# Masked attention with residual and norm: both maxima and the attention of the preceding block ahead of a block's scores, and the last row sums added up by TensorE

## The chip, the core and the metric

One NeuronCore of a Trainium2 chip runs the whole program. The metric is the time of one execution on the device in microseconds (us). The engines are TensorE (PE, its weight loads are shown apart as PEld), VectorE (DVE), ScalarE (ACT), GpSimd (POOL) and SyncE (SP, which issues the transfers). Each has its own queue and works through it in order; the kernel makes them wait for each other with semaphores that it places by hand.

## The reference, cut to what matters

```python
# x: (8, 1024, 256) f32, adj: (8, 1024, 1024) bool, four weights 256 x 256, bo: 256
q, k, v = split_heads(x @ Wq), split_heads(x @ Wk), split_heads(x @ Wv)    # 4 heads of 64
sim = einsum('bhid,bhjd->bhij', q, k) * 64 ** -0.5
sim = where(adj[:, None], sim, -finfo.max)
attn = softmax(sim, axis=-1)
out = einsum('bhij,bhjd->bhid', attn, v)
out = out.transpose(0, 2, 1, 3).reshape(8, 1024, 256) @ Wo + bo
y = x + out
return (y - mean(y)) / sqrt(var(y) + 1e-5)                                  # over the last axis
```

## The kernel before, in words

**Phases and blocks.** A batch has two phases `pp`, one for each pair of heads, so there are 16 phases `s`. A phase has eight blocks `n`. Blocks 0 to 3 work on the first half of the 512 + 512 queries, blocks 4 to 7 on the second; a block takes 256 keys, as two tiles `a` of 128 keys, for both heads of the pair. Scores are held transposed, keys on the partitions and queries along the row.

**The steps of a block on TensorE.** `("s", (n, a))` is `scores`: for each of the two heads three products of split operands (L373) and one that subtracts the row maximum (L379), each 64 rows deep, so that the two heads' matmuls run side by side in the two halves of the array. `("max", (n, a))` is `maxima` (L408): plain scores, not transposed, for the row maxima of a later half; it too is 64 rows deep. `("att", n - 1)` is `attend` of the block before (L391): probabilities times values, 128 rows deep and 64 columns wide, the two heads again side by side. Then come steps that differ from block to block (`extra` and `after`): a projection (`prj`, L425), the values (`v`, L434), the output projection (`o`, L450), the row sums (`l`, L442, in blocks 1 and 5) and the transposed maxima (`mt`, L415, in blocks 3 and 7), all 128 rows deep.

**The other engines.** VectorE takes the scores as they come: `mask` (L556) for each bank of scores, `maxima` (L573) for each bank of maxima. It also normalises the attention output (`normalise`, L600), adds the residual (L606) and takes statistics. ScalarE makes the probabilities, `exp` (L728), copies projections (L739, L747), values (L754) and row sums (L761), converts masks (L719), and takes logarithm and exponential for a reciprocal (L731, L733). GpSimd adds a block's probabilities into `psums` (`sum_block`, L877 for the first block of a half, L882 for the others), refines the reciprocals (L852 to L857) and splits projections (L868).

**What sets the order.** `phase_order` returns a list of steps for each block, and TensorE, VectorE and ScalarE all walk through the same list, each doing its own part of a step. GpSimd takes the blocks one by one: `sum_block` first, then the block's other work.

```python
        if n % 4 == 3:
            order += [("max", (n, 0)), ("max", (n, 1)), ("s", (n, 0)), ("s", (n, 1))]
        else:
            order += [("max", (n, 0)), ("s", (n, 0)), ("s", (n, 1)), ("max", (n, 1))]
        order += [("att", n - 1)] if n else [("att_before", 7)]
```

**Banks.** Six PSUM banks go round in a ring (`BankRing`), two for a `s` or `max` step and one for `prj`, `mt`, `v`, `o` or `l`. `take` makes TensorE wait until the bank's former content has been read: by `exp` for scores, by the reduction for maxima, by ScalarE's second copy for a projection. A step that is left out in the first or last phases still moves the ring on (`skip`). The output of `attend` has two banks of its own.

**Probabilities.** `probs` has four buffers, one for each block, two tiles in each. `exp` of block n waits until block n - 4 has been attended to and summed (L724, L725).

**The waits of attention.** `attend_tile` waits for the probabilities of its tile (L388). At the first block of a half it also waits for `normalise` of the same half of the phase before (L385), which reads what it overwrites.

**The end of the program.** In the last phase there are no maxima from block 4 on and no projections. GpSimd sums blocks 4 and 5 of it, VectorE adds block 6 (`sum_block(6)`, L564, after its masks of block 7), and TensorE itself adds block 7 on top of `psums` while it makes the row sums (L528 to L536). From these row sums hang the last reciprocals, the last output projections, the residual, the statistics and the store.

Of the kernel before, what the change touches and what calls it, by code (L numbers as in the profile page):

```python
# [9 lines left out]
ALU = mybir.AluOpType  # L10
# [4 lines left out]
HALF = 512  # L15
# [11 lines left out]
def phase_order(pp, first=False, last=False):  # L27

    extra = {
        0: {0: [("prj", (0, 2))], 1: [("o", 0)], 2: [("v", 3)], 3: [("prj", (1, 2))], 4: [("o", 1)], 5: [("o", 2)],
            6: [("prj", (2, 2)), ("conv", 0)], 7: [("prj", (3, 2))]},
        1: {0: [("prj", (0, 2)), ("dev", 0)], 1: [("o", 3)], 2: [("prj", (1, 2)), ("conv", 1)], 3: [("prj", (2, 2)), ("scale", 0)],
            4: [("prj", (3, 2)), ("scale", 2), ("dev", 1)], 5: [("v", 0), ("conv", 2)], 6: [("v", 1), ("scale", 4)],
            7: [("v", 2), ("scale", 6), ("conv", 3)]},
    }[pp]
    after = {0: {0: [("norm", 0)], 4: [("norm", 1)], 5: [("st", 0)], 6: [("st", 1)], 7: [("agg", 0)]},
             1: {0: [("norm", 0)], 1: [("st", 2)], 2: [("st", 3)], 4: [("norm", 1), ("agg", 1)]}}[pp]  # L40
    if first:

        extra = {0: [("v", 1), ("conv", 3)], 1: [("v", 2)], 2: [("v", 3)], 3: [("prj", (0, 2))], 4: [("prj", (1, 2))],
                 6: [("prj", (2, 2)), ("conv", 0)], 7: [("prj", (3, 2))]}
        after = {}
    if last:

        extra = {0: {1: [("o", 0)], 2: [("v", 3)], 4: [("o", 1)], 5: [("o", 2)], 6: [("o", 3)], 7: [("dev", 0)]},
                 1: {2: [("dev", 1), ("scale", 0)], 3: [("scale", 2)], 4: [("scale", 4)], 5: [("scale", 6)]}}[pp]
        after = {0: {0: [("norm", 0)], 4: [("norm", 1)], 5: [("st", 0)], 6: [("st", 1), ("agg", 0)], 7: [("st", 2)]},  # L50
                 1: {0: [("norm", 0)], 1: [("st", 3), ("agg", 1)], 4: [("norm", 1)]}}[pp]
    blocks = []
    for n in range(8):
        order = [("mt", 0)] if first and n == 0 else []
        if n % 4 == 3:
            order += [("max", (n, 0)), ("max", (n, 1)), ("s", (n, 0)), ("s", (n, 1))]
        else:
            order += [("max", (n, 0)), ("s", (n, 0)), ("s", (n, 1)), ("max", (n, 1))]
        order += [("att", n - 1)] if n else [("att_before", 7)]
        if n % 4 == 3:  # L60
            order.append(("mt", n // 4 + 1))
        order += after.get(n, [])
        if n % 4 == 1:
            order.append(("l", 0 if n > 4 else 1))
        blocks.append(order + extra.get(n, []))
    return blocks
# [51 lines left out]
def masked_attention_residual_norm(nc, xt, x, adj, adjt, wq, wk, wv, wo, bo, out):  # L118
    B, N, D = x.shape
    H = 4  # L120
    DH = D // H
    PAIRS = H // 2
    T = N // P
    KT = D // P
    SCALE = DH ** -0.5
    RING = 4
# [10 lines left out]
    with ExitStack() as ctx:  # L137
# [66 lines left out]
        def n_unit(s, n, a, h):  # L204
            return s * 32 + (4 * n + 2 * a + h + 1)
# [7 lines left out]
        def n_half(s, f):  # L213
            return s * 2 + (f + 1)

        def n_sum(s, n):
            return s * 14 + (n // 4) * 7 + (n % 4) * 2 + 1
# [135 lines left out]
        def _(pe):  # L353
            ring = BankRing(all_banks)

            def take(kind, idx, b, pp):
                banks = []
                for bank, before in ring.take(kind, idx, b, pp):
                    if before is not None:
                        pe.wait_ge(*bank_free(*before))  # L360
                    banks.append(bank)
                return banks
# [152 lines left out]
            drive(body)  # L515


            end = 2 * B - 1
            pe.wait_ge(S["n_done"], n_half(end, 0))
            bank, = take("o", 0, B, 0)  # L520
            output(0, bank)
            banks = [take("l", 1, B, 0)[0], take("l", 1, B, 0)[0]]
            attend_tile(end, T - 1, 0)
            pe.wait_ge(S["sum_done"], n_sum(end, T - 2))
            for c in range(2):
                qs = slice(c * HALF // 2, (c + 1) * HALF // 2)
                for h in range(2):
                    nc.tensor.matmul(banks[c][h * DH:(h + 1) * DH, 0:HALF // 2], ones[:], psums[:, h, 1, qs], start=True, stop=False)  # L528
                for h in range(2):
                    nc.tensor.matmul(banks[c][h * DH:(h + 1) * DH, 0:HALF // 2], ones[:], probs[(T - 1) % RING][:, h, 0, qs],  # L530
                                     start=False, stop=False)
            pe.wait_ge(S["p_ready"], n_unit(end, T - 1, 1, 1))
            for c in range(2):
                qs = slice(c * HALF // 2, (c + 1) * HALF // 2)
                for h in range(2):
                    last = nc.tensor.matmul(banks[c][h * DH:(h + 1) * DH, 0:HALF // 2], ones[:], probs[(T - 1) % RING][:, h, 1, qs],  # L536
                                            start=False, stop=True)
                last.then_inc(S["l_full"], 1)
            attend_tile(end, T - 1, 1).then_inc(S["pv_done"], 1)
# [7 lines left out]
        def _(dve):  # L547
            ring = BankRing(all_banks)

            def mask(s, n, a, banks):  # L550
# [3 lines left out]
                for h in range(2):  # L554
                    dve.wait_ge(S["st_full"], n_unit(s, n, a, h))
                    nc.vector.scalar_tensor_tensor(out=banks[h][:], in0=mask_t[:, j, f * HALF:(f + 1) * HALF], scalar=-1.0, in1=banks[h][:],  # L556
                                                   op0=ALU.add, op1=ALU.add).then_inc(S["masked"], 1)

            def sum_block(n):

                for a in range(2):
                    dve.wait_ge(S["p_ready"], n_unit(2 * B - 1, n, a, 1))
                    dve.wait_ge(S["sum_done"], n_sum(2 * B - 1, n - 1) + a)
                    nc.vector.tensor_tensor(out=psums[:, :, 1], in0=psums[:, :, 1], in1=probs[n % RING][:, :, a],  # L564
                                            op=ALU.add).then_inc(S["sum_done"], 1)

            def maxima(s, i, a, banks):
                if a == 0:
# [69 lines left out]
            def body(b, par, first, last):  # L638
                for pp in range(2):
                    s = b * 2 + pp  # L640
                    for kind, idx in steps_of(b, pp):
                        if not present(kind, idx, pp, first, last):
                            ring.skip(kind)
                            continue
                        banks = [bank for bank, _ in ring.take(kind, idx, b, pp)] if kind in BANKS_OF else []
                        if kind == "s":
                            if last and pp == 1 and idx == (7, 0):
                                normalise(s, 0)
                            mask(s, *idx, banks)
                            if last and pp == 1 and idx == (7, 1):  # L650
                                sum_block(6)
                        elif kind == "max":
                            maxima(*max_of(s, idx[0]), idx[1], banks)
                        elif kind == "mt":
                            rows(s, idx, banks[0])
                        elif kind == "norm":
                            normalise(s - 1, idx)
                        elif kind == "o":
                            residual(b - 1, idx, banks[0])
                        elif kind == "st":  # L660
                            statistics(b - 1, idx)
                        elif kind == "agg":
                            aggregate(b - 1, slice(idx * T // 2, (idx + 1) * T // 2))
# [173 lines left out]
        def _(pool):  # L837
# [73 lines left out]
            def body(b, par, first, last):  # L911
                for pp in range(2):
                    s = b * 2 + pp
                    for n, block in enumerate(blocks_of(b, pp)):
                        if (pp, n) == (1, 0 if last else 2) and not first:
                            deviation(b - 1, 0)
                        if (pp, n) == (1, 3 if last else 5) and not first:
                            deviation(b - 1, 1)
                        if not (last and pp == 1 and n > 5):
                            sum_block(s, n)  # L920
                        for kind, idx in block:
                            if kind == "prj" and present(kind, idx, pp, first, last):
                                low_part(s + idx[1], idx[0])
                        if n == 0 and s > 0:
                            exact_reciprocal(s - 1, 1)
                        if n == 4:
                            exact_reciprocal(s, 0)
                        if (pp, n) == (0, 3) and not first:
                            add_bias(b - 1, 1)
                        if (pp, n) == (1, 7):  # L930
                            add_bias(b, 0)
                if last:
                    add_bias(b, 1)
# [35 lines left out]
```

## Time and profile before

| | |
|---|---|
| three runs | 899.29, 899.40 and 900.45 us, median 899.40 us |
| the profiled execution | 899.79 us, of which the profile's span is 897.4 us |
| TensorE's mean granted clock | 0.993 of full speed |
| PE, DVE, ACT, POOL busy | 859.7, 751.9, 533.2, 774.3 us |
| chain of work that ended last | PE 88%, DVE 4%, POOL 3%, ACT 2%, issue 2% |

The span runs from the first to the last instruction of the program. Busy time of PE counts matmuls from their start to a modelled end, and these overlap; so the starts of successive groups tell more about TensorE than the durations. "x8" counts instructions: a matmul in full f32 is issued as two.

### The profile page before, as it was taken

What the parts mean: (1) busy time and instruction counts of PE and PEld (TensorE: products, weight loads), DVE (VectorE), ACT (ScalarE), POOL (GpSimd) and SP (SyncE); (2) the same over time, 40 slices, a digit from 0 to 9 for tenths busy, and PEclk for the clock granted to TensorE, in tenths of its full rate; (3) what the DMA queues carried; (4) which work ended last, traced back from release to release, by engine and by line L of the source; (5) the groups of instructions that cost most, each with busy time, mean ns of one, the idle gap of its engine ahead of it and who ended that gap; (6) DMA issues with size and microseconds to landing.
All of it is one profiled execution on the core that took longest, in us unless ns stands there. A gap on an engine that the chain in (4) does not pass through costs nothing.

```text
span 897.4 us, 15613 instructions
## 1 busy us (share of the span) xinstructions
PE 859.7 (96%) x5414; PEld 433.4 (48%) x5414; DVE 751.9 (84%) x1846; ACT 533.2 (59%) x895; POOL 774.3 (86%) x512
## 2 busy tenths in 40 slices
PE   8999999999999999999999999999999999999865
PEld 3544455445454445444455445445455445554432
DVE  5788878988888978888888988888878988899955
ACT  5656664557645676466764667555774557644542
POOL 3569998889998899988998989988989889998891
PEclk9999999999999999999999999999999999999997
DMA  6101030001500024000330003300042001200021
GB/s 194 60 24 37 12 118 24 13 2 42 158 25 12 2 71 129 25 12 1 107 95 24 13 1 124 101 1 12 25 134 66 12 1 57 86 1 1 24 71 47
DMA packets 40540, 44.11 MB, mean 49 GB/s; under 512 B 1936, under 2 KB 36368, under 8 KB 40464
## 3 DMA queue, kind: packets, MB, share of 16 engines
q1 hardware_dynamic: 39920, 42.87, 15.0%
q8 instruction: 44, 0.72, 0.3%
q10 hardware_dynamic: 544, 0.26, 0.1%
q14 instruction: 32, 0.26, 0.1%
HBM read 34.73 MB, written 8.39 MB: 48 GB/s over the span
## 4 chain that ended last, share of the span: by engine, by line
PE 88%; DVE 4%; POOL 3%; ACT 2%; issue 2%; POOLq 0%; DVEq 0%; ACTq 0%
PE ot_ps L391 24%; PE ps L373 20%; PE ps L425 12%; PE ps L408 9%; PE ps L434 6%; PE ps L379 6%; PE ps L450 5%; PE ps L442 3%; POOL psums L882 2%; DVE ps L573 2%; DVE ps L556 1%; DVE psums L564 1%; PE ps L415 1%; ACT probs L728 0%; PE ps L490 0%
## 5 line engine op out<-in xcount | busy, mean ns | idle before, releaser
L882 POOL TENSOR_TENSOR psums<-psums,probs 128x1024 f32<-128x1024 f32 x188 | 446.9, 2377 | 24.6 <-ACT probs L728 5.6
L728 ACT ACTIVATE probs<-ps 128x512 f32<-128x512 f32 x512 | 292.7, 597 | 222.6 <-DVE ps L556 222.1
L573 DVE CUSTOM_DVE_ANT_0 ps<-ps,mask_n 128x512 f32<-128x512 f32 x512 | 342.2, 717 | 90.9 <-PE ps L408 82.8
L556 DVE SCALAR_TENSOR_TENSOR ps<-mask_t,ps 128x512 f32<-128x512 uint8 x512 | 321.1, 696 | 7.3 <-PE ps L379 7.1
L391 PE MATMUL ot_ps<-probs,v_sb 128*64 128x512 f32 x1024 | 248.1, 605 | 0.0
L373 PE MATMUL ps<-staged 64*128 64x512 f32 x1536 | 231.6, 403 | 14.2 <-DVE mx L573 8.8
L373 PEld LDWEIGHTS ps<-staged 64*128 64x128 f32 x1536 | 145.1, 185 | 67.1 <-DVE mx L573 29.3
L408 PE MATMUL ps<-staged 64*128 64x512 f32 x512 | 115.5, 460 | 3.1 <-ACT staged L739 1.5
L391 PEld LDWEIGHTS ot_ps<-probs,v_sb 128*64 128x64 f32 x1024 | 62.2, 136 | 113.4 <-issue 113.2
L379 PE MATMUL ps<-mrow,sel 64*128 64x512 f32 x512 | 106.0, 393 | 0.0
L408 PEld LDWEIGHTS ps<-staged 64*128 64x128 f32 x512 | 48.4, 184 | 98.3 <-issue 49.6
L868 POOL TENSOR_TENSOR staged<-plain,staged 128x512 fp32r<-128x512 f32 x64 | 82.2, 1284 | 15.5 <-ACT plain L747 15.4
L852 POOL TENSOR_TENSOR sums<-sums,rsum 128x512 f32<-128x512 f32 (+1 forms) x32 | 40.9, 1277 | 55.6 <-ACT rsum L733 55.5
L877 POOL TENSOR_TENSOR psums<-probs 128x1024 f32<-128x1024 f32 x32 | 76.0, 2375 | 4.1 <-ACT probs L728 4.1
L739 ACT ACTIVATE staged<-ps 128x512 fp32r<-128x512 f32 x64 | 38.3, 599 | 67.5 <-PE ps L425 67.5
L573 DVE DVE_READ_ACCUMULATOR2_ANT mx<- 128x1 f32 x512 | 72.9, 142 | 0.0
L434 PE MATMUL ps<-wv,xt_sb 128*64 128x256 f32 x512 | 60.7, 379 | 0.6 <-ACT probs L728 0.6
L719 ACT ACTIVATE mask_n<-adj_u 128x2048 bf16<-128x2048 uint8 x32 | 61.1, 1910 | 0.0
L450 PE MATMUL ps<-wo,ot 128*64 128x256 f32 x512 | 60.5, 379 | 0.0
L425 PE MATMUL ps<-xt_sb,wq 128*64 128x512 f32 x256 | 60.5, 593 | 0.0
L425 PE MATMUL ps<-xt_sb,wk 128*64 128x512 f32 x256 | 60.5, 593 | 0.0
L379 PEld LDWEIGHTS ps<-mrow,sel 64*128 64x128 f32 x512 | 52.2, 184 | 7.2
(68 smaller groups left out, 596.9 us busy)
## 6 DMA issues: line engine op xcount, KB each, us to landing
adj_u<-in_adj_dram SPq DMA_DIRECT2D x32, 256.0 KB, 4.3
mask_t<-in_adjt_dram SPq DMA_DIRECT2D x32, 256.0 KB, 4.2
y<-in_x_dram SPq DMA_DIRECT2D x16, 512.0 KB, 3.8
xt_sb<-in_xt_dram SPq DMA_DIRECT2D x15, 512.0 KB, 3.6
out_dram<-y SPq DMA_DIRECT2D x15, 512.0 KB, 2.9
xt_sb<-in_xt_dram SPq DMA_DIRECT2D x2, 256.0 KB, 3.4
out_dram<-y SPq DMA_DIRECT2D x2, 256.0 KB, 3.0
wv<-in_wv_dram SPq DMA_DIRECT2D x1, 256.0 KB, 6.3
```

What stands on the lines that cost most here:

```text
L373: nc.tensor.matmul(banks[h][:], keys[own, js], queries[own, fs], start=keys is hi[r][1] and queries is hi[r][0], stop=False)
L379: nc.tensor.matmul(banks[h][:], sel[own], mrow[own], start=False, stop=True).then_inc(S["st_full"], 1)
L391: last = nc.tensor.matmul(ot_ps[h * DH:(h + 1) * DH, f], v_sb[:, j, c:c + DH], probs[n % RING][:, h, a], start=(j == 0), stop=(j == T - 1))
L408: nc.tensor.matmul(banks[h][:], hi[r][0][own, i * P:(i + 1) * P], hi[r][1][own, a * HALF:(a + 1) * HALF], start=True, stop=True).then_inc( ...
L425: last = nc.tensor.matmul(bank[half], w_sb[which][:, kt, pp * P + half.start:pp * P + half.stop], xt_sb[:, kt, f * HALF:(f + 1) * HALF], s ...
L434: last = nc.tensor.matmul(bank[half, t * D:(t + 1) * D], xt_sb[:, kt, j * P + half.start:j * P + half.stop], w_sb[2][:, kt, :], start=(kt ...
L450: last = nc.tensor.matmul(bank[half, t * D:(t + 1) * D], ot[:, kt, i * P + half.start:i * P + half.stop], w_sb[3][:, kt, :], start=(kt == ...
L556: nc.vector.scalar_tensor_tensor(out=banks[h][:], in0=mask_t[:, j, f * HALF:(f + 1) * HALF], scalar=-1.0, in1=banks[h][:], op0=ALU.add, op ...
L573: nc.vector.tensor_tensor_reduce(out=banks[h][:], in0=banks[h][:], in1=mask_n[:, i, a * HALF:(a + 1) * HALF], scale=1.0, scalar=-3.0e38, o ...
L728: nc.scalar.activation(probs[n % RING][:, h, a], banks[h][:], ACT.Exp, scale=SCALE * BIG).then_inc(S["p_ready"], 1)
L868: nc.gpsimd.tensor_tensor(out=lo[s % 3][which][:, fs], in0=plain[:, which, fs], in1=hi[s % 3][which][:, fs].bitcast(F32), op=ALU.subtract) ...
L882: nc.gpsimd.tensor_tensor(out=psums[:, :, f], in0=psums[:, :, f], in1=both[:, :, a], op=ALU.add).then_inc(S["sum_done"], 1)
```

## The change

Every block now has one order: both steps of maxima, the attention of the preceding block, both steps of scores, then the rest. Before, three blocks of four had the two steps of scores between the two of maxima and attention behind them all, and the fourth had maxima, scores, attention.

At the end of the program VectorE's `sum_block(6)` goes, and GpSimd's `sum_block(5)` of the last phase too. TensorE adds the probabilities of blocks 5, 6 and 7 itself: it multiplies all six tiles by `ones`, and `psums` (which now holds block 4 alone) as well, into the two banks of the row sums. Four of the tiles come ahead of the output projection `output(0, first)`, which stood at the head of this stretch before. GpSimd's `add_bias` of the last batch's first half moves from block 7 to block 5 of the last phase.

```diff
     blocks = []
     for n in range(8):
         order = [("mt", 0)] if first and n == 0 else []
-        if n % 4 == 3:
-            order += [("max", (n, 0)), ("max", (n, 1)), ("s", (n, 0)), ("s", (n, 1))]
-        else:
-            order += [("max", (n, 0)), ("s", (n, 0)), ("s", (n, 1)), ("max", (n, 1))]
-        order += [("att", n - 1)] if n else [("att_before", 7)]
+        attention = [("att", n - 1)] if n else [("att_before", 7)]
+        order += [("max", (n, 0)), ("max", (n, 1))] + attention + [("s", (n, 0)), ("s", (n, 1))]
...
             end = 2 * B - 1
-            pe.wait_ge(S["n_done"], n_half(end, 0))
-            bank, = take("o", 0, B, 0)
-            output(0, bank)
+            first, = take("o", 0, B, 0)
             banks = [take("l", 1, B, 0)[0], take("l", 1, B, 0)[0]]
-            attend_tile(end, T - 1, 0)
-            pe.wait_ge(S["sum_done"], n_sum(end, T - 2))
-            for c in range(2):
-                qs = slice(c * HALF // 2, (c + 1) * HALF // 2)
-                for h in range(2):
-                    nc.tensor.matmul(banks[c][h * DH:(h + 1) * DH, 0:HALF // 2], ones[:], psums[:, h, 1, qs], start=True, stop=False)
-                for h in range(2):
-                    nc.tensor.matmul(banks[c][h * DH:(h + 1) * DH, 0:HALF // 2], ones[:], probs[(T - 1) % RING][:, h, 0, qs],
-                                     start=False, stop=False)
+            parts = [probs[n % RING][:, :, a] for n in (5, 6, 7) for a in range(2)]
+            for n, part in enumerate(parts[:5] + [psums[:, :, 1]]):
+                if n == 4:
+                    pe.wait_ge(S["n_done"], n_half(end, 0))
+                    output(0, first)
+                    attend_tile(end, T - 1, 0)
+                if n == 5:
+                    pe.wait_ge(S["sum_done"], n_sum(end, 4))
+                for c in range(2):
+                    for h in range(2):
+                        nc.tensor.matmul(banks[c][h * DH:(h + 1) * DH, 0:HALF // 2], ones[:], part[:, h, c * HALF // 2:(c + 1) * HALF // 2],
+                                         start=n == 0, stop=False)
             pe.wait_ge(S["p_ready"], n_unit(end, T - 1, 1, 1))
...
-            def sum_block(n):
-
-                for a in range(2):
-                    dve.wait_ge(S["p_ready"], n_unit(2 * B - 1, n, a, 1))
-                    dve.wait_ge(S["sum_done"], n_sum(2 * B - 1, n - 1) + a)
-                    nc.vector.tensor_tensor(out=psums[:, :, 1], in0=psums[:, :, 1], in1=probs[n % RING][:, :, a],
-                                            op=ALU.add).then_inc(S["sum_done"], 1)
...
                             mask(s, *idx, banks)
-                            if last and pp == 1 and idx == (7, 1):
-                                sum_block(6)
...
-                        if not (last and pp == 1 and n > 5):
+                        if not (last and pp == 1 and n > 4):
                             sum_block(s, n)
...
-                        if (pp, n) == (1, 7):
+                        if (pp, n) == (1, 5 if last else 7):
                             add_bias(b, 0)
```

## Rows read from the trace of the kernel before

**Rows 1.** The page: busy us (share of the span) and instructions of each engine.

```profile
PE 859.7 (96%) x5414; PEld 433.4 (48%) x5414; DVE 751.9 (84%) x1846; ACT 533.2 (59%) x895; POOL 774.3 (86%) x512
```

**Rows 2.** Waits in the whole span: us in total, times, longest.

```profile
PEld ps L373 <- DVE mx L573: 29.3, 53, 1.0
```

**Rows 3.** Timeline, PE: start us, us, instructions [idle before]; ends of the long stretch.

```profile
50.62 0.50 PE L408 MATMUL ps<-staged 64*128 64x512 f32 x2
...
773.18 0.50 PE L408 MATMUL ps<-staged 64*128 64x512 f32 x2
```

**Rows 4.** Timeline, PE: blocks 3, 4 and 5 of one phase.

```profile
416.34 0.73 PE L408 MATMUL ps<-staged 64*128 64x512 f32 x4
417.69 0.97 PE L373 MATMUL ps<-staged 64*128 64x512 f32 x6 [0.61 <-DVE mx L573]
...
421.53 0.39 PE L415 MATMUL ps<-ident,m 128*64 128x128 f32 x4
421.75 1.89 PE L425 MATMUL ps<-xt_sb,wk 128*64 128x512 f32 x8
423.56 0.50 PE L408 MATMUL ps<-staged 64*128 64x512 f32 x2
423.90 0.86 PE L373 MATMUL ps<-staged 64*128 64x512 f32 x6
424.59 0.40 PE L379 MATMUL ps<-mrow,sel 64*128 64x512 f32 x2
...
425.91 0.44 PE L408 MATMUL ps<-staged 64*128 64x512 f32 x2
426.28 1.94 PE L391 MATMUL ot_ps<-probs,v_sb 128*64 128x512 f32 x8
428.05 1.89 PE L425 MATMUL ps<-xt_sb,wq 128*64 128x512 f32 x8
429.86 0.50 PE L408 MATMUL ps<-staged 64*128 64x512 f32 x2
...
434.35 1.03 PE L442 MATMUL ps<-psums,ones 128*64 128x512 f32 x4
435.20 1.90 PE L434 MATMUL ps<-wv,xt_sb 128*64 128x256 f32 x16
437.03 0.50 PE L408 MATMUL ps<-staged 64*128 64x512 f32 x2
```

**Rows 5.** Timeline, PE: the last phase from its first row sums to block 7.

```profile
858.16 1.08 PE L442 MATMUL ps<-psums,ones 128*64 128x512 f32 x4 [2.44 <-POOL psums L882]
...
861.24 1.94 PE L391 MATMUL ot_ps<-probs,v_sb 128*64 128x512 f32 x8
863.11 0.97 PE L373 MATMUL ps<-staged 64*128 64x512 f32 x6
863.92 0.39 PE L379 MATMUL ps<-mrow,sel 64*128 64x512 f32 x2
...
865.17 1.94 PE L391 MATMUL ot_ps<-probs,v_sb 128*64 128x512 f32 x8
866.94 1.90 PE L450 MATMUL ps<-wo,ot 128*64 128x256 f32 x16
```

**Rows 6.** Timeline, all engines: from a block's scores to its probabilities.

```profile
848.04 0.43 PE L379 MATMUL ps<-mrow,sel 64*128 64x512 f32 x2
...
848.47 2.49 DVE L556 SCALAR_TENSOR_TENSOR ps<-mask_t,ps 128x512 f32<-128x512 uint8 x4 [0.74 <-PE ps L379]
...
849.28 2.31 ACT L728 ACTIVATE probs<-ps 128x512 f32<-128x512 f32 x4 [0.53 <-DVE ps L556]
```

**Rows 7.** Timeline, DVE and PE: the last row sums.

```profile
869.98 6.55 DVE L564 TENSOR_TENSOR psums<-psums,probs 128x1024 f32<-128x1024 f32 x2 [1.71 <-POOL psums L882]
...
876.59 1.12 PE L528 MATMUL ps<-psums,ones 128*64 128x256 f32 x4 [6.89 <-DVE psums L564]
...
880.06 1.75 PE L536 MATMUL ps<-probs,ones 128*64 128x256 f32 x8
```

**Rows 8.** Timeline, POOL: the sum of block 3 of the phase of rows 4.

```profile
426.98 4.89 POOL L882 TENSOR_TENSOR psums<-psums,probs 128x1024 f32<-128x1024 f32 x2
```

More of the change, by code:

```diff
@@ L535, in _ @@
                 for h in range(2):
-                    last = nc.tensor.matmul(banks[c][h * DH:(h + 1) * DH, 0:HALF // 2], ones[:], probs[(T - 1) % RING][:, h, 1, qs],
+                    last = nc.tensor.matmul(banks[c][h * DH:(h + 1) * DH, 0:HALF // 2], ones[:], parts[5][:, h, qs],
                                             start=False, stop=True)
```

## The prediction, made before the changed kernel ran

> **What bounds the kernel now.** I read the page first: TensorE is busy for 96% of the span, the next engines for 86 and 84% [rows 1]. Then the timeline of PE, and there the starts of successive groups, since busy time hides both short waits and slow starts. Last came the waits, the end of the program on all engines, and how long a block's scores take to become probabilities.
>
> Between 50.62 us (block 4 of the first phase) and 773.18 us (the first block of the last batch) 108 blocks pass in 722.56 us, 6.69 us a block [rows 3]. Inside, TensorE is almost never idle. What it does wait for is small and often: 29.3 us in total are put down to the reductions of maxima in front of L373's weight loads [rows 2], and block 3 shows one such wait of 0.61 us at its first scores [rows 4]. The bank that is awaited there was a projection's, which ScalarE copies twice, or one of scores or maxima. So the long stretch is set by what TensorE issues, plus short waits for banks.
>
> The last phase is different. Its row sums of the first half wait 2.44 us for GpSimd [rows 5], and those of the second wait 6.89 us for VectorE's sum of block 6, which takes 6.55 us [rows 7].
>
> **The change, part by part: the order.** It adds no matmul in the long stretch, and it changes what stands next to what. Maxima and scores are 64 rows deep; attention and the steps at a block's end are 128 deep. Before, a block is one run of 64-row matmuls, then one of 128-row ones: one round trip. After, it is maxima (64), attention (128), scores (64), the rest (128): two round trips. In block 3 it was one as well.
>
> What a switch costs stands in the starts. A pair of 512-column f32 matmuls takes 0.43 us (two pairs of row sums, 434.35 to 435.20), and a pair in the 64-row form 0.23 (three pairs, 423.90 to 424.59). Attention followed by a projection takes 1.77 us (426.28 to 428.05): four pairs are 1.72, and 0.05 is the entry. Attention followed by scores takes 1.87 (861.24 to 863.11): the exit costs another 0.10. Eight pairs of scores should take 1.85 at 0.23; between two attentions they take 2.06 (863.11 to 865.17), so 0.21 for coming in and going out [rows 4, 5]. Block 7 of the last phase is in fact the new order without maxima, and nothing in it waits. One more round trip is therefore 0.10 + 0.21 + 0.05 = 0.36 us.
>
> The new block, if nothing waits, is: first maxima to second 0.34 (423.56 to 423.90), second maxima to attention 0.37 (425.91 to 426.28), attention 1.87, scores 2.06, and the rest 0.05 + 1.82 (a projection takes 1.81, 428.05 to 429.86, the values 1.83, 435.20 to 437.03) [rows 4, 5]. The sum is 6.51. Of four blocks one has row sums as well (0.85) and one the transposed maxima (0.22, 421.53 to 421.75), so four blocks take 27.11 us, against 4 x 6.69 = 26.76 before. Block by block: block 3 took 7.22 and will take 6.73; block 4 took 6.30 and will take 6.51; block 5 took 7.17 and will take 7.36 [rows 4]. The order takes the waits of block 3 away and charges the other three.
>
> Put the other way, the old waits were 6.69 - (6.51 - 0.36) - (0.85 + 0.22) / 4 = 0.27 us a block, and the switches cost 0.36. The difference, 0.087 us a block, makes 9.4 us over the 108 blocks. For four blocks ahead of them and eight behind I choose the same rate, 120 in all: **+10.4 us**.
>
> Are the waits really gone? From the first scores' L379 to the end of four exponentials is 849.28 + 2.31 - 848.04 = 3.55 us [rows 6]. In the new block the first L379 starts 0.34 + 0.37 + 1.87 + 0.81 = 3.39 us in (0.81 from 863.11 to 863.92, rows 5), so the masks run from 3.82 to 6.31 and the exponentials end at 6.94. The next attention wants its first tile at 6.51 + 0.71 = 7.22 and its second at 8.1; they are ready at 5.8 and 6.94. Banks: maxima take those of the scores of the block before, exponentiated at 5.2 to 6.94, at 6.51 and 6.85 (in the ring's order the one that is freed last goes to the scores, at 9.1); scores take a projection's at 9.1, copied by about 8.1; the second scores take those of the maxima, reduced long before. I see no wait, and bound them from below by nothing and from above by half of the old ones, 0.13 a block or 16 us.
>
> What is queued behind is late instead. Row sums come at about the same place, but ScalarE's copy of them stands behind the exponentials of the same block: before it could start 434.35 + 1.03 - 429.86 = 5.5 us into the block, now 6.94, so 1.4 later. GpSimd's reciprocal and its three sums for the next half hang on that copy. In the long stretch the sum of block 3 ends at 431.87, and TensorE wants it at 434.35: a margin of 2.5 [rows 4, 8], of which 1.4 goes, so it costs nothing. In the last phase GpSimd is the bound and there is no margin: the wait of 2.44 us grows, and the first row sums come 1.4 us later, at 859.56 [rows 5].
>
> **The end.** From there: row sums 0.85, attention of block 5 1.72 + 0.10, scores of block 6 at 862.23. Their exponentials end at 862.23 + 0.81 + 3.55 = 866.6. Attention of block 6 stands right behind these scores and waits for the second tile until then, a wait that the old order did not have; with 0.86 + 0.10 for that half, block 7's scores start at 867.6, against 863.11 before. They end at 869.7; the second bank of the row sums is free when the first exponential is through, at 868.4 + 1.24 + 0.58 = 870.2 (849.28 - 848.04, and a quarter of 2.31, rows 6). Then four tiles with `ones` at 0.87 each (876.59 to 880.06 holds four such groups, rows 7), 3.47 us, the output projection 1.71, half an attention 0.86, two more tiles 1.73: the last tile starts at 878.0. Before, it starts at 880.06 [rows 7]. VectorE's 6.55 us and 6.89 of idle TensorE go, and come back as 2 us: **-2.1 us**. It is at best -5.3 (866.94 + 1.71 + 0.86 and six tiles, if nothing slips) and at worst 0. GpSimd's moved `add_bias` lies in time that its dropped sum leaves free, ahead of the last reciprocal; uncovered it would be some 2.5 us.
>
> The sum is +10.4 - 2.1 = +8.3 us. The profiled execution, 899.79 us, would become 908.1, and the median of 899.40 becomes **907.7**.
>
> **The rivals.** (A) is this forecast, 904 to 911.
>
> (B) New waits beside the switches. The tightest spot: in blocks 1 and 5 attention overwrites what `normalise` reads, and this now stands behind the masks of the block before, ready at 6.31 + 0.68 = 7.0 against 7.22. VectorE has residuals and statistics in the same place. Half a microsecond there in 30 blocks, or 0.07 in each of 120, is another 8 us: 916. For it speaks that VectorE is 84% busy [rows 1], and now idles in each block until the scores come. GpSimd would decide if the copies came 2.5 us later, not 1.4.
>
> (C) The other side: the switches cost less than the waits removed. With x for a round trip the time is 899.4 + 120 (x - 0.27) - 2.1, so it is faster from x below 0.27; at half price (0.18) 886.5, with free switches 864.9. For it: the weight loads of the next form might be hidden, the more so where the array is kept fed. Against it: the 0.10 and 0.21 stand in a stretch in which TensorE waits for nothing [rows 5].
>
> The Trainium skill bears on this rival: "TensorE: Matmul & The Clock Gate", section "Step-by-step: what each phase is for", says that weight loads are pulled ahead of running matmuls when the row groups do not conflict or the load goes to the background buffer. By that alone the second round trip is hidden, and the sum would come out at (C)'s 864.9. Against that stands "TensorEngine Tiling (Array Packing)", "Key Properties": a change of tiling mode drains the engine. The trace agrees with the second, with its 0.36 us for a round trip.
>
> (D) No difference: the rate is half of mine (+5) and the end gives all its 5.3 back.
>
> **How the numbers follow.** (A) 0.55, (B) 0.25, (C) 0.12, (D) 0.08. A measurement of this kernel tells 0.2%, 1.8 us, from no change. Faster than 897.6 takes most of (C), 0.10; within it lie (D) and the tips of (A) and (C), 0.08 in all; slower is the rest, 0.82. The range runs from 899, which leaves (C) out, to 916, which leaves out half of (B)'s upper part. The likeliest case alone is 904 to 911.
>
> **What would show it.** In the changed profile: four blocks of the middle take 27.1 us; attention to scores 1.87, scores to the next step 2.06, block 3 near 6.7; no waits for L573 in front of L373; the first row sums of the last phase with a longer wait on GpSimd; no L564, and the last tile some 2 us earlier relative to them. Wrong would be: a middle under 26.7 us for four blocks (then the switch is cheap), or waits of attention for `normalise` or probabilities (then B).

## The result, and the profile after

The changed kernel takes 909.50 us (median of four runs, 908.07 to 909.84) where the kernel before takes 899.86 in the same comparison: a ratio of 1.0104, 95% interval 1.0087 to 1.0122. It is slower by 9.6 us; 8.3 were forecast. The profiled execution took 909.46 us, its span is 907.7.

TensorE is still the busiest engine, as in [rows 1]:

```profile
PE 881.6 (97%) x5446; PEld 412.9 (45%) x5446; DVE 758.9 (84%) x1844; ACT 524.7 (58%) x895; POOL 767.6 (85%) x510
```

The long stretch of [rows 3] now runs from 52.16 to 780.43 us, 728.27 us for the same 108 blocks. In the window view (us, then busy us and instructions of PE, PEld, DVE, ACT and POOL, the granted clock, the share and rate of the transfers) TensorE is idle for only 1.4 us of it, where it was idle for 10.6 us of the stretch before:

```profile
52.16:780.43 728.27, 726.84 (x4499) 336.06 (x4498) 631.16 (x1524) 439.34 (x749) 652.92 (x421) 1.00 0.14 46
```

The waits of the scores' weight loads that [rows 2] puts at 29.3 us are gone, down to the 1.4 us of the last line here. The weight loads of maxima wait longer for ScalarE's exponentials, 41.7 us and not 27.0, and those of attention now for `normalise`; but in the long stretch all this leaves TensorE idle for no more than the 1.4 us above:

```profile
PEld ps L404 <- ACT probs L716: 41.7, 73, 1.4
...
PEld ot_ps L387 <- DVE ot L590: 14.3, 30, 2.7
...
PEld ps L369 <- DVE mx L563: 1.4, 2, 0.8
```

And these are blocks 4 and 5 of the phase of [rows 4], on PE. Lines have moved: L404 is maxima, L387 attention, L369 and L375 scores, L421 a projection, L438 row sums, L430 values.

```profile
429.15 0.80 PE L404 MATMUL ps<-staged 64*128 64x512 f32 x4
429.88 1.94 PE L387 MATMUL ot_ps<-probs,v_sb 128*64 128x512 f32 x8
431.75 0.96 PE L369 MATMUL ps<-staged 64*128 64x512 f32 x6
432.54 0.40 PE L375 MATMUL ps<-mrow,sel 64*128 64x512 f32 x2
...
433.80 1.94 PE L421 MATMUL ps<-xt_sb,wq 128*64 128x512 f32 x8
435.66 0.73 PE L404 MATMUL ps<-staged 64*128 64x512 f32 x4
436.32 1.94 PE L387 MATMUL ot_ps<-probs,v_sb 128*64 128x512 f32 x8
438.19 0.97 PE L369 MATMUL ps<-staged 64*128 64x512 f32 x6
...
440.26 1.08 PE L438 MATMUL ps<-psums,ones 128*64 128x512 f32 x4
441.17 1.90 PE L430 MATMUL ps<-wv,xt_sb 128*64 128x256 f32 x16
443.00 0.73 PE L404 MATMUL ps<-staged 64*128 64x512 f32 x4
```

Block 4 takes 6.51 us (6.30 before) and block 5 takes 7.34 (7.17). Attention to scores is 1.87, scores to the next step 2.05 to 2.07, and no row has an idle time behind it. Block 3, which took 7.22 in [rows 4], takes 6.68.

Where the time went can be read from landmarks that both traces have, all starts on PE: the transposed maxima of block 3 in the first phase (A) and of block 7 in the phase ahead of the last batch (B), those of block 7 in the last batch's first phase (C), the last phase's row sums of its first half (D), and the last tile with `ones` (E). Stretches in us, for these two kernels and for those of the experiments:

```
                start-A   A-B      per 4 blocks   B-C     C-D     D-E     E-end   span
before           48.59    722.55   26.76          52.01   35.02   21.89   17.36   897.4
after            50.07    728.26   26.97          53.34   39.52   19.90   16.64   907.7
order_only       50.24    728.09   26.97          53.34   39.56   22.98   17.53   911.7
end_only         49.51    722.41   26.76          52.03   34.99   18.07   16.63   893.6
last_old         50.47    728.23   26.97          53.33   36.14   18.06   16.61   902.8
norm_early       50.51    728.23   26.97          52.69   37.55   20.98   16.64   906.6
more_switches    50.91    763.27   28.27          55.45   37.13   18.41   16.61   941.8
block3_end       48.68    711.00   26.33          51.59   35.84   19.26   16.64   883.0
mt_late          49.75    703.64   26.06          50.41   34.98   17.47   16.66   872.9
one_trip         54.15    861.60   31.91          57.69   33.52   25.04   16.65   1048.7
```

In mt_late the transposed maxima of A and B stand at the end of their block and those of C do not, so its first column holds, and its B-C lacks, some 1.7 us of a block's work.

Of the 10.3 us by which the span grows, 5.7 lie in A to B, 1.3 in B to C and 4.5 in C to D; D to E and the tail give back 2.0 and 0.7. The first column grows by 1.5 us; it holds 0.5 us by which the first transposed maxima start later (26.12 against 25.66 us), ahead of anything that changed.

### The profile page after: what moved, and what is told of

It reads as the page before. It is cut to its first block, busy times and chain, and to the rows that moved or that the text cites. A ratio compares the mean times of both kernels' runs of the same rounds, so it can differ in the third digit from the quotient of the medians.

```text
span 907.7 us, 15668 instructions
## 1 busy us (share of the span) xinstructions
PE 881.6 (97%) x5446; PEld 412.9 (45%) x5446; DVE 758.9 (84%) x1844; ACT 524.7 (58%) x895; POOL 767.6 (85%) x510
## 4 chain that ended last, share of the span: by engine, by line
PE 92%; ACT 4%; DVE 2%; issue 1%; POOL 0%; ACTq 0%; DVEq 0%; POOLq 0%
PE ot_ps L387 26%; PE ps L369 21%; PE ps L421 13%; PE ps L404 9%; PE ps L375 6%; PE ps L430 6%; PE ps L446 5%; ACT probs L716 3%; PE ps L438 3%; DVE ps L554 1%; PE ps L411 1%; PE ps L528 1%; DVE ps L563 0%; PE ps L486 0%; ACT y L763 0%
## 5 line engine op out<-in xcount | busy, mean ns | idle before, releaser
L870 POOL TENSOR_TENSOR psums<-psums,probs 128x1024 f32<-128x1024 f32 x186 | 441.6, 2374 | 25.1 <-ACT probs L716 6.1
L563 DVE CUSTOM_DVE_ANT_0 ps<-ps,mask_n 128x512 f32<-128x512 f32 x512 | 338.0, 723 | 48.7 <-PE ps L404 37.9
L387 PE MATMUL ot_ps<-probs,v_sb 128*64 128x512 f32 x1024 | 251.6, 611 | 5.7 <-ACT probs L716 5.4
L369 PE MATMUL ps<-staged 64*128 64x512 f32 x1536 | 234.2, 409 | 0.1
L369 PEld LDWEIGHTS ps<-staged 64*128 64x128 f32 x1536 | 134.8, 185 | 127.4 <-issue 103.7
L387 PEld LDWEIGHTS ot_ps<-probs,v_sb 128*64 128x64 f32 x1024 | 62.5, 137 | 122.7 <-issue 92.5
L404 PE MATMUL ps<-staged 64*128 64x512 f32 x512 | 99.2, 453 | 8.7 <-ACT probs L716 6.1
L375 PE MATMUL ps<-mrow,sel 64*128 64x512 f32 x512 | 102.3, 393 | 0.0
L404 PEld LDWEIGHTS ps<-staged 64*128 64x128 f32 x512 | 42.5, 184 | 90.7 <-issue 43.7
L421 PE MATMUL ps<-xt_sb,wq 128*64 128x512 f32 x256 | 61.6, 602 | 0.0
L430 PE MATMUL ps<-wv,xt_sb 128*64 128x256 f32 x512 | 61.6, 382 | 0.0
L707 ACT ACTIVATE mask_n<-adj_u 128x2048 bf16<-128x2048 uint8 x32 | 61.3, 1915 | 0.0
L421 PE MATMUL ps<-xt_sb,wk 128*64 128x512 f32 x256 | 61.3, 599 | 0.0
L375 PEld LDWEIGHTS ps<-mrow,sel 64*128 64x128 f32 x512 | 48.6, 184 | 11.0
L446 PEld LDWEIGHTS ps<-wo,ot 128*64 128x64 f32 x512 | 36.8, 137 | 28.6 <-issue 15.3
```

The costliest lines, as they stand in the source:

```text
L369: nc.tensor.matmul(banks[h][:], keys[own, js], queries[own, fs], start=keys is hi[r][1] and queries is hi[r][0], stop=False)
L375: nc.tensor.matmul(banks[h][:], sel[own], mrow[own], start=False, stop=True).then_inc(S["st_full"], 1)
L387: last = nc.tensor.matmul(ot_ps[h * DH:(h + 1) * DH, f], v_sb[:, j, c:c + DH], probs[n % RING][:, h, a], start=(j == 0), stop=(j == T - 1))
L404: nc.tensor.matmul(banks[h][:], hi[r][0][own, i * P:(i + 1) * P], hi[r][1][own, a * HALF:(a + 1) * HALF], start=True, stop=True).then_inc( ...
L421: last = nc.tensor.matmul(bank[half], w_sb[which][:, kt, pp * P + half.start:pp * P + half.stop], xt_sb[:, kt, f * HALF:(f + 1) * HALF], s ...
L430: last = nc.tensor.matmul(bank[half, t * D:(t + 1) * D], xt_sb[:, kt, j * P + half.start:j * P + half.stop], w_sb[2][:, kt, :], start=(kt ...
```

## The experiments

Each kernel was timed in three rounds against the kernel before; a ratio is to that kernel, with its 95% interval.

**order_only and end_only: the two parts by themselves.** The first has the new `phase_order` and the old end of the program, the second the reverse.

> The new order of the blocks with the old end of the program. If the order is what costs (the theory of the prediction: one more round trip of tiling for each block, less the waits it removes, and a later last phase), the trace of the changed kernel gives +1.1 us up to block 4, +5.7 in the long stretch, +2.1 and +3.7 in the two phases of the last batch, 12.6 in all, and the old end hangs on GpSimd's chain from the first row sums as before: 912.5 us. Rival: the order is about neutral and the new end is what lost time: 900 us, within 2.

> The old order with the new end (TensorE adds blocks 5, 6 and 7 itself). The prediction's way: scores of block 7 start at 863.1 us as before, TensorE waits for a bank of the row sums until about 868.4, then 3.5 us of sums, 1.7 of output projection, 0.9 of attention and 1.7 of sums bring the last tile to 876.2 instead of 880.1, so 895 to 896 us. Rival: the output projection and the seven sums fill what VectorE's sum took, no gain: 899 to 900. Rival with the whole idle time of 6.9 us won: 892.5.

order_only took 912.15 us, 1.0148 (1.0133 to 1.0164); end_only 895.04 us, 0.9957 (0.9942 to 0.9971). In the table order_only agrees with after up to D, and end_only with before up to D, within 0.2 us from A on. The order is what costs, and the new end is a gain in either order: 4.5 us from D on with the old order, 4.0 with the new. In end_only TensorE's rows at the end of the program show what the new end is made of:

```profile
869.24 3.62 PE L531 MATMUL ps<-probs,ones 128*64 128x256 f32 x32
872.69 1.90 PE L449 MATMUL ps<-wo,ot 128*64 128x256 f32 x16
874.42 1.03 PE L390 MATMUL ot_ps<-probs,v_sb 128*64 128x512 f32 x4
875.27 1.03 PE L531 MATMUL ps<-probs,ones 128*64 128x256 f32 x8
876.14 1.03 PE L531 MATMUL ps<-psums,ones 128*64 128x256 f32 x8
877.00 1.03 PE L537 MATMUL ps<-probs,ones 128*64 128x256 f32 x8
```

Four tiles take 3.45 us, the output projection 1.73, half an attention 0.85, two tiles 1.73, and none of them waits.

**more_switches: one round trip more, and nothing else.** The changed kernel, with attention's second tile between the two steps of scores.

```diff
-        attention = [("att", n - 1)] if n else [("att_before", 7)]
-        order += [("max", (n, 0)), ("max", (n, 1))] + attention + [("s", (n, 0)), ("s", (n, 1))]
+        attention = [[("att", (n - 1, a))] if n else [("att_before", (7, a))] for a in range(2)]
+        order += [("max", (n, 0)), ("max", (n, 1))] + attention[0] + [("s", (n, 0))] + attention[1] + [("s", (n, 1))]
```

> The changed kernel with the attention's two tiles parted: the second one stands between the two steps of scores, which adds one more round trip between 128-row and 64-row matmuls to every block and no work. By the price of a switch read from the starts (exit 0.10, scores in and out 0.20, entry 0.05) this is 0.35 us for each of 127 blocks, +44 us: 953 us, within 4. Rival: a switch costs nothing by itself and the changed order lost its time to something else: 909.5 us, within 3.

944.07 us, 1.0505 (1.0488 to 1.0523). A block on PE (L405 maxima, L387 attention, L369 the scores' first products; its row sums and output projection are left out here):

```profile
426.13 0.73 PE L405 MATMUL ps<-staged 64*128 64x512 f32 x4
426.80 1.08 PE L387 MATMUL ot_ps<-probs,v_sb 128*64 128x512 f32 x4
427.81 0.97 PE L369 MATMUL ps<-staged 64*128 64x512 f32 x6
...
428.94 1.08 PE L387 MATMUL ot_ps<-probs,v_sb 128*64 128x512 f32 x4
429.95 0.96 PE L369 MATMUL ps<-staged 64*128 64x512 f32 x6
...
433.81 0.50 PE L405 MATMUL ps<-staged 64*128 64x512 f32 x2
```

From the first maxima at 426.13 to the next at 433.81 are 7.68 us, against 7.33 for such a block after: 0.35 for a round trip with no wait in it. Over A to B it is 35.0 us in 108 blocks, 0.32 each: blocks 0 and 4 grow by only 0.26 on the mean, as a wait for a bank that after has there (the part on the long stretch, below) is gone, and the others by 0.34 to 0.35. I had expected 953 us within 4, so 9 are missing: nearly 3 in these blocks, and most of the others in the last phase, which gets shorter (C to E 55.5 against 59.4). The granted clock is 1.00 all through it, while after has two stretches near half of that. The rival, that switches are free, is out.

**last_old: the old order in the last phase alone.**

> The changed kernel with the old order in the last phase alone. If the last phase lost its 3.7 us up to the first row sums, and some 2 us behind them, to attention standing right behind the scores it needs (and to the lower clock after such waits), both come back: 904 us, within 1.5. Rival: the last phase is late only because the phases before it left it late: 909 us.

904.07 us, 1.0059 (1.0044 to 1.0074). C to D shrinks from 39.52 to 36.14 and D to E from 19.90 to 18.06, 5.2 us together; the whole span is 4.9 shorter. That is as expected. The new order does its worst where TensorE has little else to do.

**norm_early: is it `normalise` that attention waits for there?** In the changed kernel VectorE's `normalise` of blocks 0 and 4 was moved from behind the masks to ahead of them.

> The changed kernel with VectorE's normalise in blocks 0 and 4 moved ahead of the masks, behind the reductions of the maxima. In the changed kernel attention of blocks 0 and 4 starts 0.05 us after normalise ends in the last batch (at 787.4, 842.2 and 865.6 us) and 0.20 to 0.29 us after it everywhere else. If normalise, standing behind the masks, is what attention waits for in the last phase, and the low clock behind these waits comes of them (theory: new waits decide there), the last batch wins 1.1 us at the third place, some 0.5 at each of the others and 1.3 of clock: 906.5 us, within 1; the long stretch stays. Rival: the exponentials come as late as normalise and set the start: 909 us.

908.26 us, 1.0094 (1.0077 to 1.0111): 1.2 us better by the medians, where 3 were expected, and the intervals of the two ratios overlap, so the trace must speak. Attention had three places in the last batch where it started 0.05 us after `normalise`.

- The first, 787.5 us of after: its wait of 0.56 us is gone, and B to C is 0.65 shorter.
- The second, 842.2 us: nothing is won. Attention starts 2.41 us after the block's first maxima, against 2.40, for the masks and exponentials now stand behind `normalise`, and the second maxima wait 1.58 us for these, not 0.94.
- The third, 865.7 us: attention starts 1.57 us after the last matmuls of the scores, not 2.63.

C to D is 2.0 us shorter, but 1.35 of this is another thing: the attention at 834.1 us takes 1.87 us to the next scores and not 3.22, at a granted clock of 1.00 instead of 0.57. It stands ahead of the first `normalise` of the phase, and no run shows that the move brought this about. D to E is 1.1 longer: the row sums (L440) now wait for GpSimd, and the attention behind them (L389) takes 3.5 us to the next scores, where 1.87 is usual:

```profile
868.97 1.19 PE L440 MATMUL ps<-psums,ones 128*64 128x512 f32 x4 [2.02 <-POOL psums L872]
869.88 3.58 PE L389 MATMUL ot_ps<-probs,v_sb 128*64 128x512 f32 x8
```

So `normalise` set the start of attention in the first and third places, at a price of some 0.6 and 1.1 us. The gain at the third place went into the wait for GpSimd.

**block3_end: the new order only where the old one waits.** The new end, the new order in blocks 3 and 7, the old one elsewhere.

> The old order with the new end, and the new order in blocks 3 and 7 of each phase alone. There the old order waits most: these blocks take 7.02 to 7.22 us before and 6.68 after, while the others take 6.16 to 6.36 before and 6.46 to 6.51 after. If the gain and the loss belong to the single blocks (theory), each of 27 or 28 pairs of such blocks gives back 0.34 to 0.54, 12 us in all: 895.0 - 12 = 883 us, within 3. Rival: the second round trip in one block makes the neighbours wait or shifts the waits for banks into blocks 0 and 4: 892 to 896 us.

884.65 us, 0.9835 (0.982 to 0.985), within what was expected. Four blocks take 26.33 us, 0.42 less than in end_only. Gain and loss do belong to the single blocks; so the changed kernel had taken a gain of some 11 us in blocks 3 and 7 and paid about 17 for it in the others.

**mt_late: no added switch and no such wait.** The new end and the old order; in blocks 3 and 7, but for the last batch, the old order of the other blocks, and the transposed maxima behind the projection or values. The edit is against the changed kernel.

```diff
-        order += [("max", (n, 0)), ("max", (n, 1))] + attention + [("s", (n, 0)), ("s", (n, 1))]
-        if n % 4 == 3:
+        if n % 4 == 3 and last:
+            order += [("max", (n, 0)), ("max", (n, 1)), ("s", (n, 0)), ("s", (n, 1))] + attention
+        else:
+            order += [("max", (n, 0)), ("s", (n, 0)), ("s", (n, 1)), ("max", (n, 1))] + attention
+        if n % 4 == 3 and last:
             order.append(("mt", n // 4 + 1))
...
+        if n % 4 == 3 and not last:
+            order.append(("mt", n // 4 + 1))
```

> The old order with the new end; blocks 3 and 7 get the order of the others (maxima, scores, scores, maxima, attention), with the transposed maxima behind the projection or values, except in the last batch. No round trip is added and the waits of blocks 3 and 7 should go: they would take 6.15 + 0.22 and some 0.15 of the usual waits, 6.5 us, against 7.02 to 7.22. 26 to 28 pairs of them at 0.5 to 0.7 each: 895.0 - 17 = 878 us, within 3. Rival: VectorE's reductions of the second maxima and the row of maxima for block 4 come too late there, a new wait of 0.5 us or more: 890 to 895 us.

874.85 us, 0.9727 (0.9712 to 0.9741), faster than both kernels and 0.15 us below the range expected. 20.2 us of it are against end_only, which has the same end; the new end is the rest. TensorE is idle for 0.2 us of the long stretch. Block 3 on PE, the same block as the first of [rows 4] (L410 maxima, L375 scores, L393 attention, L427 projection, L417 transposed maxima):

```profile
406.65 0.50 PE L410 MATMUL ps<-staged 64*128 64x512 f32 x2
406.99 0.86 PE L375 MATMUL ps<-staged 64*128 64x512 f32 x6
...
408.00 0.97 PE L375 MATMUL ps<-staged 64*128 64x512 f32 x6
...
409.01 0.42 PE L410 MATMUL ps<-staged 64*128 64x512 f32 x2
409.36 1.94 PE L393 MATMUL ot_ps<-probs,v_sb 128*64 128x512 f32 x8
411.13 1.89 PE L427 MATMUL ps<-xt_sb,wk 128*64 128x512 f32 x8
412.85 0.39 PE L417 MATMUL ps<-ident,m 128*64 128x128 f32 x4
413.17 0.51 PE L410 MATMUL ps<-staged 64*128 64x512 f32 x2
```

It takes 6.52 us: 7.22 before, 6.68 after. VectorE has the row maxima at 412.55, 0.3 us ahead of the transposed maxima, so the new wait that the rival named does not come about, and blocks 0 and 4 take 6.23 us where most took 6.30 before.

**one_trip: what the added round trip buys.** The changed kernel with the rest of each block between attention and the scores, so that the scores meet the following block's maxima.

```diff
-        order += [("max", (n, 0)), ("max", (n, 1))] + attention + [("s", (n, 0)), ("s", (n, 1))]
+        rest = list(after.get(n, []))
+        if n % 4 == 1:
+            rest.append(("l", 0 if n > 4 else 1))
+        order += [("max", (n, 0)), ("max", (n, 1))] + attention + rest + extra.get(n, []) + [("s", (n, 0)), ("s", (n, 1))]
...
-        order += after.get(n, [])
-        if n % 4 == 1:
-            order.append(("l", 0 if n > 4 else 1))
-        blocks.append(order + extra.get(n, []))
+        blocks.append(order)
```

> The changed kernel with the rest of a block (projection, values, output, row sums) straight behind attention, ahead of the scores, so that the scores stand next to the following block's maxima: the added round trip is gone again, except where the transposed maxima still follow the scores. Theory: the round trip buys the time in which scores become probabilities. Without the rest between scores and attention, attention wants its first tile 1.7 us after the first scores' last matmuls and finds it at 2.4, and maxima wait for the same exponentials as banks: some 1.0 us of waits for 0.36 saved, +0.5 us in each of 90 to 120 blocks: 955 to 970 us. Rival: switches are the whole cost and the latency is hidden by VectorE being ahead: 909.5 - 32 = 878 us.

1052.40 us, 1.1705 (1.1686 to 1.1725). The direction is the theory's, the size is more than twice what I expected: four blocks take 31.91 us, 1.2 us more for each block than after. The waits are where they were expected, at the second maxima, whose bank is that of the first scores just ahead of them:

```profile
448.11 0.85 PE L369 MATMUL ps<-staged 64*128 64x512 f32 x6
...
449.04 0.39 PE L404 MATMUL ps<-staged 64*128 64x512 f32 x2
450.38 0.50 PE L404 MATMUL ps<-staged 64*128 64x512 f32 x2 [0.95 <-ACT probs L716]
```

and the waits view puts 124.6 us to them:

```profile
PE ps L404 <- ACT probs L716: 124.6, 123, 1.8
```

I had expected 1.0 us of such waits in a block, and 1.03 is what they are in the long stretch. What I had not expected are 0.13 us of other waits in front of maxima, and that the 0.36 us saved by the round trip do not show: the blocks grow by a little more than TensorE's idle time does. Why was not separated. VectorE is not late here. It waits for the scores and takes the first of them 0.4 to 0.5 us after L375 starts on them, in all blocks of the stretch but one, as it does in after. ScalarE follows:

```profile
448.31 2.49 DVE L554 SCALAR_TENSOR_TENSOR ps<-mask_t,ps 128x512 f32<-128x512 uint8 x4 [0.35 <-PE ps L375]
...
449.12 2.31 ACT L716 ACTIVATE probs<-ps 128x512 f32<-128x512 f32 x4 [1.74 <-DVE ps L554]
```

In about a third of the blocks the exponentials start later than this row's 0.81 us behind the masks, mostly behind ScalarE's conversion of a mask (L707), and there the second maxima wait 1.34 us on the mean, against 0.87 in the others.

## Why the prediction was right, point by point, and where it was off

**The switches cost and the waits go: right.** The added round trip was forecast at 0.36 us from three intervals. After shows them as forecast, 1.87 from attention to scores and 2.05 to 2.07 from there to the next step, and more_switches measures the trip by itself at 0.35. The scores' weight loads wait 1.4 us for the reductions of maxima, not 29.3. Rival (C), the cheap switch, falls: the first weight load of the scores behind attention starts at 431.74 us, with the matmul that it serves at 431.75 and not ahead of it. Of the two pages cited beside this rival, the trace agrees with "TensorEngine Tiling (Array Packing)", "Key Properties" of the Trainium skill, that a change of tiling mode drains the engine, as far as the price of 0.35 us goes.

**The rate of the long stretch: forecast 0.087 us a block, measured 0.053.** The mis-sized term is the 0.37 from maxima to attention. I read it in block 4 of [rows 4]; there it is longer in the new kernel too (two maxima and the step to attention take 0.73, 429.15 to 429.88), but in most other blocks they take 0.66 and not 0.71 (435.66 to 436.32). In block 4 of after the 0.07 more are a wait for a bank: the weight load of the second maxima starts 0.07 us after the last exponential of the block before ends (429.35), and so it does in each of the 27 blocks 0 and 4 of the stretch. In more_switches this load is not held up, and blocks 0 and 4 take 0.66 too. So four blocks take 26.97 us and not 27.11, and the stretch grows by 5.7 us, not 9.4. One row of one block stood for a whole class.

**Probabilities and the margin of `normalise`: right in the long stretch; banks: not quite.** The walk had the last exponential at 6.94 and the second maxima at 6.85 us, and saw no wait; this is the bank above. I had `normalise` ready 0.22 us ahead of attention; in the trace of after the next attention starts 0.20 to 0.29 us after it ends in the whole stretch. In the last batch this margin is used up in three of four places, two of them in the last phase:

```profile
841.49 0.68 DVE L590 TENSOR_TENSOR ot<-ot_ps,rsum 128x512 f32<-128x512 f32 x1
...
842.23 1.94 PE L387 MATMUL ot_ps<-probs,v_sb 128*64 128x512 f32 x8 [0.57 <-ACT probs L716]
```

```profile
864.93 0.69 DVE L590 TENSOR_TENSOR ot<-ot_ps,rsum 128x512 f32<-128x512 f32 x1
...
865.67 3.54 PE L387 MATMUL ot_ps<-probs,v_sb 128*64 128x512 f32 x8 [2.24 <-ACT probs L716]
```

The view names ScalarE as the releaser, but `normalise` ends at 842.17 and 865.62, 0.05 us ahead of attention both times. So (B)'s mechanism is at work there; by norm_early it costs some 1.1 us at 865.67, and at 842.23 the exponentials are as late when it is taken away.

**The last phase: forecast +1.4, measured +4.5 (C to D).** This step failed. I let only ScalarE's copy of the row sums slip, and with it GpSimd's chain. The copy did slip: in block 1 of the phase it starts 2.19 us after the row sums (848.34 and 846.15), where it was 1.08 (835.60 and 834.52). But these row sums are themselves 3.1 us later, counted from C, and GpSimd's chain is late by both, 4.2 us. What I left out is that TensorE itself falls behind in these blocks, which have little or nothing to put between producer and consumer. Attention stands right behind the scores it needs, and waits at 842, 859 and 866 us; the second maxima wait for the bank of the exponentials at 834, 841 and 854. I had walked one such wait of attention, for block 6 behind the first row sums, and none for the blocks ahead of them. In the end the row sums do not wait for GpSimd at all, so the longer wait that I had named as a sign is missing; they start 0.5 us after its sum has ended:

```profile
865.83 4.87 POOL L870 TENSOR_TENSOR psums<-psums,probs 128x1024 f32<-128x1024 f32 x2
...
871.20 1.08 PE L438 MATMUL ps<-psums,ones 128*64 128x512 f32 x4
```

How TensorE fell behind is in the larger part the clock. From C to D it is idle for 7.2 us, against 5.9 before. In two places the granted clock is near the lower of its two levels, 1.2 instead of 2.4 GHz (0.57 and 0.56, behind the instructions of POOL in the rows of the window view below), and attention takes 3.2 and 3.5 us until the next scores, not 1.87, which makes 2.95. One place is behind the wait of 2.24 us shown above, the other behind waits of maxima:

```profile
833.93 0.50 PE L404 MATMUL ps<-staged 64*128 64x512 f32 x2 [0.62 <-ACT probs L716]
...
834.37 3.29 PE L387 MATMUL ot_ps<-probs,v_sb 128*64 128x512 f32 x8
```

```profile
834.30:837.90 3.60, 3.60 (x12) 1.00 (x12) 3.35 (x11) 0.52 (x3) 3.46 (x2) 0.57 0.00 0
865.60:869.40 3.80, 3.73 (x10) 1.02 (x12) 0.02 (x1) 1.15 (x3) 3.62 (x3) 0.56 0.37 115
```

The 1.35 us of the first place made GpSimd's chain late too. Of the 1.6 of the second some 0.4 at most could be won by itself, since GpSimd's sum ends at 870.70. last_old takes 3.4 of the 4.5 us back. Its granted clock is 1.00 from C to D, and its row sums wait for GpSimd again, for 2.36 us.

**The new end: forecast -3.5 from the first row sums on, measured -2.0, and -0.7 in the tail.** The sums are as in the walk:

```profile
883.30 3.67 PE L528 MATMUL ps<-probs,ones 128*64 128x256 f32 x32 [1.16 <-ACT probs L716]
...
886.78 1.93 PE L446 MATMUL ps<-wo,ot 128*64 128x256 f32 x16
...
889.37 1.06 PE L528 MATMUL ps<-probs,ones 128*64 128x256 f32 x8
...
891.09 1.06 PE L534 MATMUL ps<-probs,ones 128*64 128x256 f32 x8
```

Block 7 came later than walked: two attentions on the way wait for exponentials, at 872 and 878 us, and I had only one. And the bank of the row sums is free 2.5 us after block 7's first L375, not 1.8 (880.81 to 883.30). The 0.87 us for a tile came out right for a wrong reason: the four groups of [rows 7] are half a tile each, at the lower clock (0.50 from 876.5 to 880.0 us in the trace of before), and a whole tile at full clock takes the same 0.86. The last tile of before, at 880.06 [rows 7], still runs partly at that clock and takes 1.58 us to the attention behind it, against 0.86 now: these are the 0.7 us of the tail.

So the sum of +8.3 met +9.6 in the times and +10.3 in the profiled spans. In the spans the long stretch was 3.7 us too dear, the last phase and the end 3.9 too cheap, and the twelve blocks ahead of and behind the stretch, forecast at 1.0, took 2.8, of which 0.5 came ahead of anything that changed; the verdict rests on the price of a switch, which was measured, and the nearness of the total is partly luck.

## What to carry to other kernels

Read what stands next to what. On a TensorE that is fed without gaps, changing between a 64-row and a 128-row form costs a fixed 0.35 us for a round trip here, and a reorder that removes waits by adding one pays only where the wait was longer: take it in those blocks alone, or move the late consumer (here the transposed maxima) instead, which was worth 2.3% beside the new end's 0.4. An order that is safe in the full blocks can be the wrong one in a tail with little work, where a step that stands right behind its producer waits for the whole way through the other engines.

## What the runs showed that I had not expected

Short waits can cost more than themselves. After two waits of 0.71 and 0.62 us with two matmuls between them (832 to 834 us of after) the granted clock of the next 3.6 us was 0.57 (0.60 in order_only), and attention took 3.2 us instead of 1.87; in norm_early, with waits of 0.70 and 0.61 at the same place, it stayed at 1.00. And the best of four executions of the changed kernel, 908.07 us, has a mean granted clock of 0.996 where the other three have 0.994. Which wait brings the clock down was not settled.
